# Unread 16-bit matmuls on TensorE while a norm or split is computed, at eleven places

## The chip, the cores and the metric

The program runs on one core of one Trainium2 chip. The metric is the device time of one execution in microseconds; before the change its median over 3 runs is 1797.18 us (1794.49 to 1797.65).

## The reference

The reference takes 256 nodes of 768 features and sends them through four layers. Each layer norms the nodes, adds the results of a graph step and of a mixing step, norms again and adds a feed-forward step:

```python
xn = _layernorm(x, axis=-1)
x = x + _L3_gnn_ref(xn, ...) + _L3_mix_ref(xn[None], ...)[0]
x = x + _L3_ffn_ref(_layernorm(x, axis=-1)[None], ...)[0]
```

The graph steps are a gated relational convolution (layer 0), a plain graph convolution (1), a two-level single-head graph attention (2) and a twelve-head graph attention (3). The mixing steps are four kinds of attention. The feed-forward steps are eight experts (layer 0), a routed softmax attention with a second norm (1), a gated softmax attention (2), and a softmax attention with eight adapters (3). What matters here is that every products stage follows a layer norm over 768 features, and that four of them also need their normed input split into two rounded parts, because they multiply in three passes of rounded 32-bit words.

## The kernel before

The kernel is one long program per engine. A `Lane` holds stages in order; each stage has a generator per engine (`t` TensorE, `v` VectorE, `a` ScalarE, `p` GpSimd, `s` and `l` the two DMA lists of SyncE), and `side_by_side` walks them. Where a segment has one lane (the lanes named start, main, main1, main2, main3), each engine simply gets the stages in the order in which they were made. Where a segment has two (graph and mix), their stages are interleaved by the stages' planned times. So TensorE's order is fixed when the program is built, and it executes it in order, waiting on semaphores.

A lane hands out the eight PSUM banks in turn (`lane.tile()`). A tile remembers the tile that had its bank before; `fill(pe, tile)` (L200 is the wait) makes TensorE wait until that one has been drained.

The stages around the change are these. `LayerNorm` (lines L692 to L701) works on VectorE with one small power on GpSimd (L641): statistics, their sums, then the scaled rows. `ToFeatures` (L570) waits for the norm, transposes the twelve 128x128 blocks of the normed rows on TensorE, two to a tile, six tiles, and VectorE copies each tile out (L2448, or with a scale and a bias L2464). `SplitActivation` (L324 on ScalarE, L331 on VectorE) makes the two rounded parts. `PanelParts` does the same for weight panels (L289 on ScalarE, L293 on GpSimd), with two buffers in turn. `LinearFeatures` (L423) and `LinearTokens` (L496) multiply by weight panels; where the parts are rounded they run the three passes L338, L339 and L340. `Logits` (L1406) is a set of 24 narrow matmuls of 8 or 14 columns. `TurnNarrow` (L1459) transposes something small, and `Adapters` (L2293) multiplies by the adapters' first matrices. `HeadNorm` (L2261 to L2268) is a norm per head, all on VectorE but for one power. In layer 0's graph stage, L834 multiplies 16-bit one-hot columns, 512 and 256 columns in turn.

`next_norm` (three calls, ahead of layers 1, 2 and 3) makes a norm and a `ToFeatures` after the layer before. `join` (three calls, in main, main2 and main3) adds the mixing result first where there is one, and then makes the same two stages; in all three the split and the logits follow.

Of the kernel before, what the change touches and what calls it, by code (L numbers as in the profile page):

```python
# [15 lines left out]
P = 128  # L16
# [191 lines left out]
class Stage:  # L208
# [3 lines left out]
    time = 5.0  # L212
# [2184 lines left out]

class Fetch(Stage):
# [48 lines left out]
def copy(dst):  # L2447
    return lambda eng, i, ps: eng.tensor_copy(dst[:, i, :], ps)  # L2448
# [14 lines left out]
def affine(k, dst, weight, bias):  # L2463
    return lambda eng, i, ps: eng.tensor_scalar(dst[:, i, :], ps, k.col(weight, i), k.col(bias, i), ALU.mult, ALU.add)  # L2464
# [27 lines left out]
def build(nc, x_in, src, dst, edge_type, panels, cols, rows, narrow, shorts, query_t, b2, rand, head_mats,  # L2492
          a_t, bm, bb, out, last_layer=3):
    with ExitStack() as ctx:
# [223 lines left out]
        def join(other, after, eps=1e-5):  # L2718

            if other is not None:  # L2720
                after = [Vector(S, lambda dve, step: dve.tensor_tensor(X, X, other, ALU.add), after=after).done]
            joined.append(after[-1])
            n = LayerNorm(S, k, X, XN, eps, small_g, after=after)
            joined_norms.append(n.done)
            return ToFeatures(S, k, XN, copy(XNT), after=[n.done])
# [33 lines left out]
        def next_norm(after):  # L2759
            n = LayerNorm(S, k, X, XN, 1e-5, small_g, after=after)  # L2760
            return ToFeatures(S, k, XN, copy(XNT), after=[n.done])

        if last_layer >= 1:
# [32 lines left out]
            nrm = LayerNorm(S, k, tok(3), tok(4), 1e-5, small_g, after=[hid.done])  # L2796
            nT = ToFeatures(S, k, tok(4), affine(k, fea(5), "g1", "gb1"), after=[nrm.done])
# [4 lines left out]
                                     later_buffers).parts  # L2802
            q1 = LinearFeatures(S, k, [(PANELS["l1_wq"], later_parts)], KC, plus_col(k, fea(6), "l1_bq"), "V",
# [41 lines left out]
            n2 = LayerNorm(S, k, tok(12), tok(13), 1e-5, small_g, after=[merged.done])  # L2845
            n2T = ToFeatures(S, k, tok(13), affine(k, fea(14), "g2", "gb2"), after=[n2.done])
# [13 lines left out]
        if last_layer >= 2:  # L2860
# [101 lines left out]
            for dst_, name, at in ((3, "l2_qb", 0), (4, "l2_kb", 2), (5, "l2_vb", 4)):  # L2962
                r_ = row(S, name)
                if dst_ == 4:
                    qkv2 = qkv2 + PanelParts(S, k, [PANELS["l2_qkv"] + i for i in (4, 5)], later_buffers,
                                             low_after=[normed2[0].done]).parts
                lin = LinearTokens(S, k, [(PANELS["l2_qkv"] + at, later_parts)], 2, plus_row(tok(dst_), r_),
# [16 lines left out]
        if last_layer >= 3:  # L2984
# [84 lines left out]
            comb3T = u(13)[0:EX, 0:N]  # L3069
            c3T = TurnNarrow(S, k, comb3, EX, comb3T, after=[cb3.done])  # L3070
# [168 lines left out]
```

## Time and profile before

| | |
|---|---|
| runs, median of 3 | 1797.18 us (1794.49 to 1797.65) |
| profiled execution, own time | 1796.67 us |
| its span, first to last instruction | 1794.5 us |
| mean granted TensorE clock | 0.904 |
| TensorE busy | 1541.6 us (86%), 6491 matmuls |
| VectorE busy | 990.1 us (55%) |
| ScalarE busy | 501.7 us (28%) |
| GpSimd busy | 521.1 us (29%) |

The span in 40 slices of 44.9 us, with the busy share in tenths, and the granted TensorE clock in tenths:

```profile
PE   6997978979998889979998959969977888678898
DVE  5521769881018489674435543743277746775325
PEclk9998998869999799989998679989978889779899
```

A busy TensorE is not one at its peak: matmuls are pipelined, and the clock that is granted is either full (1.00, which is 2.4 GHz) or half (0.50, 1.2 GHz). The main lanes begin at about 766 us; what lies ahead of that is layer 0's graph and mixing work.

### The profile page before, as it was taken

The page shows a single profiled execution, that of the slowest core. Times are in us where ns is not written, and L with a number is a line of the kernel's source. Part 1 is how long each engine was busy: PE and PEld are TensorE (multiplying, and loading weights), DVE is VectorE, ACT ScalarE, POOL GpSimd, SP SyncE. Part 2 cuts the span into 40 slices and gives each one's busy share as a digit, 9 for nine tenths or more (in the row PEclk, how much of TensorE's full clock was granted, in tenths as well). Part 3 has the DMA queues.
Part 4 walks back from the last instruction along what each step waited for, and adds up shares of the span by engine and source line. Part 5 has one row for each costly group of instructions (what it writes and reads, how often), then busy time and mean ns, then how long its engine had stood idle before and what let it go on. Part 6 is the DMA issues. An engine that isn't in the chain of part 4 may idle for free. (4 is left out here: it accounts for less than half of the span.)

```text
span 1794.5 us, 16721 instructions
## 1 busy us (share of the span) xinstructions
PE 1541.6 (86%) x6491; PEld 1135.6 (63%) x6495; DVE 990.1 (55%) x1570; ACT 501.7 (28%) x903; POOL 521.1 (29%) x158
## 2 busy tenths in 40 slices
PE   6997978979998889979998959969977888678898
PEld 3584645546766655769976847645746657456675
DVE  5521769881018489674435543743277746775325
ACT  0011784540028555344300022200121211321112
POOL 0000767860018478457500033000025100000320
PEclk9998998869999799989998679989978889779899
DMA  4424122404434135263403042033161014101300
GB/s 168 161 90 142 42 90 71 141 27 139 165 101 131 63 114 193 93 237 138 160 17 141 1 176 97 31 140 137 53 246 36 1 39 176 62 0 67 146 0 18
DMA packets 30462, 181.71 MB, mean 101 GB/s; under 512 B 4640, under 2 KB 5152, under 8 KB 13736
## 3 DMA queue, kind: packets, MB, share of 16 engines
q1 hardware_dynamic: 30384, 180.64, 28.0%
q8 instruction: 52, 0.85, 0.2%
q14 instruction: 26, 0.21, 0.0%
HBM read 167.25 MB, written 0.79 MB: 94 GB/s over the span
## 5 line engine op out<-in xcount | busy, mean ns | idle before, releaser
L496 PE MATMUL bank<-panel,arena 128*128 128x384 f32 x1392 | 468.5, 493 | 8.6 <-ACT arena L2488 4.6
L1070 POOL TENSOR_TENSOR arena<-arena 128x1536 f32<-128x1536 f32 (+1 forms) x96 | 322.2, 3374 | 317.0 <-ACT arena L1041 317.0
L496 PEld LDWEIGHTS bank<-panel,arena 128*128 128x128 f32 x1392 | 266.8, 193 | 188.1 <-issue 7.8
L423 PE MATMUL bank<-arena,panel 128*128 128x256 f32 x1116 | 265.4, 394 | 19.3 <-ACT arena L2488 14.9
L423 PEld LDWEIGHTS bank<-arena,panel 128*128 128x128 f32 x1116 | 219.1, 198 | 57.3 <-issue 13.3
L1041 ACT ACTIVATE arena<-bank 128x512 f32<-128x512 f32 x384 | 196.7, 613 | 149.5 <-PE bank L1005 124.1
L1088 DVE TENSOR_REDUCE arena<-arena 128x32 f32<-128x2048 f32 x96 | 219.4, 2286 | 4.3 <-POOL arena L1070 1.1
L641 POOL TENSOR_TENSOR small_g<-small_g,exponents 128x2 f32<-128x2 f32 (+1 forms) x12 | 15.3, 1275 | 642.6 <-DVE small_g L697 631.4
L1005 PE MATMUL bank<-gate_pairs,gate_stack 128*128 128x512 f32 x384 | 158.4, 505 | 31.3 <-ACT arena L1041 28.2
L1005 PEld LDWEIGHTS bank<-gate_pairs,gate_stack 128*128 128x128 f32 x384 | 78.5, 207 | 93.2 <-ACT arena L1041 62.4
L1106 DVE TENSOR_TENSOR arena<-arena,bank 128x512 f32<-128x512 f32 (+1 forms) x96 | 71.9, 748 | 99.5 <-ACT arena L1041 96.7
L293 POOL TENSOR_TENSOR later_weight_low<-panel,later_weight_high 128x2304 fp32r<-128x2304 f32 x18 | 93.9, 5225 | 75.5 <-ACT later_weight_high L289 69.4
L2452 DVE COPY arena<-bank 128x384 f32<-128x384 f32 x52 | 28.7, 556 | 145.8 <-PE bank L496 145.7
L2488 ACT ACTIVATE arena<-bank,cols 128x256 f32<-128x256 f32 x51 | 22.4, 472 | 289.6 <-PE bank L2626 202.5
L570 PE MATMUL bank<-ident,arena 128*128 128x128 f32 x156 | 34.8, 393 | 68.4 <-DVE arena L701 65.0
L293 POOL TENSOR_TENSOR weight_low<-panel,weight_high 128x2304 fp32r<-128x2304 f32 x16 | 83.9, 5246 | 24.9 <-ACT weight_high L289 23.4
L289 ACT ACTIVATE later_weight_high<-panel 128x2304 fp32r<-128x2304 f32 x18 | 37.9, 2124 | 150.8 <-PE bank L340 50.5
L570 PEld LDWEIGHTS bank<-ident,arena 128*128 128x128 f32 x156 | 28.0, 205 | 75.8 <-DVE arena L701 69.8
L2022 ACT ACTIVATE arena<-bank,small_g 128x256 f32<-128x256 f32 x28 | 11.7, 470 | 198.6 <-PE bank L1966 153.2
L1698 ACT ACTIVATE arena<-bank,small_m 128x256 f32<-128x256 f32 x72 | 33.4, 470 | 107.7 <-DVE small_m L1670 107.7
L2481 DVE TENSOR_TENSOR arena<-bank,arena 128x384 f32<-128x384 f32 x40 | 21.9, 555 | 73.0 <-PE bank L496 52.8
L338 PE MATMUL bank<-later_weight_high,later_input_high 128*128 128x384 f32 x120 | 43.0, 359 | 15.7 <-issue 11.6
(353 smaller groups left out, 2416.9 us busy)
## 6 DMA issues: line engine op xcount, KB each, us to landing
panel<-in_panels SPq DMA_DIRECT2D x128, 1152.0 KB, 6.3
row_pair<-in_rows SPq DMA_DIRECT2D x15, 384.0 KB, 8.7
row<-in_rows SPq DMA_DIRECT2D x12, 384.0 KB, 6.1
gate_stack<-node_high SPq DMA_DIRECT2D x16, 192.0 KB, 2.8
gate_stack<-node_low SPq DMA_DIRECT2D x16, 192.0 KB, 3.2
gate_stack<-query_high SPq DMA_DIRECT2D x32, 96.0 KB, 2.4
gate_stack<-query_low SPq DMA_DIRECT2D x32, 96.0 KB, 2.2
arena<-in_x SPq DMA_DIRECT2D x2, 768.0 KB, 5.5
```

The costliest lines, as they stand in the source:

```text
L289: act.activation(self.high, self.load.ap, ACT.Copy).then_inc(*self.high_ready.by)
L293: pool.tensor_tensor(self.low, self.load.ap, self.high, ALU.subtract).then_inc(*self.ready.by)
L338: pe.matmul(ps, still[0], moving[0], start=start, stop=False)
L423: mm = pe.matmul(ps, w[:, c, o * P:(o + 1) * P], x[:, c, :], start=start, stop=stop)
L496: mm = pe.matmul(ps, x[:, c, t * P:(t + 1) * P], w[:, c, :], start=start, stop=stop)
L570: mm = pe.transpose(tile.ps[:, t * P:(t + 1) * P], self.x[:, t, c * P:(c + 1) * P], self.k.ident)
L1005: pe.matmul(tile.ps, self.stacks[b % 2][:, h, c * P:(c + 1) * P], self.pairs[:, n * 512:(n + 1) * 512], start=True, stop=True).then_inc(*t ...
L1041: act.activation(z[:, n * NB // 2:(n + 1) * NB // 2, h * LH:(h + 1) * LH], tile.ps.rearrange("p (n l) -> p n l", l=LH), ACT.Sigmoid).then_ ...
L1070: pool.tensor_tensor(z, z, q, ALU.mult).then_inc(*self.multiplied[i].by)
L1088: dve.tensor_reduce(self.out[:, c, b * NB:(b + 1) * NB], z, AX.X, ALU.add).then_inc(*self.summed[i].by)
L1106: self.lane.step("V", dve, dve.tensor_tensor(z, z, q, ALU.mult))
L1698: ins = act.activation(self.probs[i % 3][:, t, :], self.score[i].ps[:, t * N:(t + 1) * N], ACT.Exp, bias=self.nmax[:, i, t:t + 1], scale=s ...
```

## The change

A new stage, `KeepWarm`, takes the next bank, waits until its former user has been drained, and issues n matmuls of 16-bit words into it: 128 rows, 128 columns of the identity's bits as the stationary operand, 512 moving columns out of the row of numbers 0 to 255 seen as 16-bit words. Each overwrites the one before, and nobody reads them. Its tile counts as drained when its predecessor in the bank was, so that the next user of the bank waits for nothing new. It waits for nothing else. It stands eleven times in the program: eight times between a norm and its `ToFeatures` (18 matmuls in main's `join` and in the three `next_norm`, 26 in the `join` of main2 and of main3, 36 after the double norm of main1, 26 before main1's `n2T`), once between main1's `ToFeatures` and the split products (30), once between the query and the key products of main2 (30), and once between main3's logits and the transpose of its gate weights (24). That is 270 matmuls.

```diff
+class KeepWarm(Stage):
+
+    time = 0.0
+
+    def __init__(self, lane, k, n):
+        super().__init__(lane)
+        self.k, self.n = k, n
+        self.tile = lane.tile()
+        self.tile.drained = self.tile.before.drained
+
+    def t(self, pe):
+        fill(pe, self.tile)
+        still, moving = self.k.ident.bitcast(BF16)[:, 0:P], self.k.iota.bitcast(BF16)
+        for i in range(self.n):
+            mm = pe.matmul(self.tile.ps, still, moving, start=True, stop=True)
+        mm.then_inc(*self.tile.filled.by)
+        yield 0.0
...
@@ join
             joined_norms.append(n.done)
+            KeepWarm(S, k, 18 if other is None else 26)
             return ToFeatures(S, k, XN, copy(XNT), after=[n.done])
@@ next_norm
             n = LayerNorm(S, k, X, XN, 1e-5, small_g, after=after)
+            KeepWarm(S, k, 18)
@@ main1
             nrm = LayerNorm(S, k, tok(3), tok(4), 1e-5, small_g, after=[hid.done])
+            KeepWarm(S, k, 36)
...
                                      later_buffers).parts
+            KeepWarm(S, k, 30)
             q1 = LinearFeatures(S, k, [(PANELS["l1_wq"], later_parts)], KC, plus_col(k, fea(6), "l1_bq"), "V",
...
             n2 = LayerNorm(S, k, tok(12), tok(13), 1e-5, small_g, after=[merged.done])
+            KeepWarm(S, k, 26)
@@ main2, in the loop over query, key and value
+                if dst_ == 4:
+                    KeepWarm(S, k, 30)
                 lin = LinearTokens(S, k, [(PANELS["l2_qkv"] + at, later_parts)], 2, plus_row(tok(dst_), r_),
@@ main3
             comb3T = u(13)[0:EX, 0:N]
+            KeepWarm(S, k, 24)
             c3T = TurnNarrow(S, k, comb3, EX, comb3T, after=[cb3.done])
```

## Rows read from the trace of the kernel before

**Rows 1.** All cores: span and mean granted TensorE clock.

```profile
core 0: 1794.5 us, clock 0.904
```

**Rows 2.** The page's busy time, and TensorE's longest waits (us, times, longest).

```profile
PE 1541.6 (86%) x6491; PEld 1135.6 (63%) x6495; DVE 990.1 (55%) x1570; ACT 501.7 (28%) x903; POOL 521.1 (29%) x158
...
PE bank L570 <- DVE arena L701: 65.0, 10, 9.9
```

**Rows 3.** Timeline, layer 2's norm: start, us, engine, line, [idle before <-releaser].

```profile
1205.13 2.82 PE L570 MATMUL bank<-ident,arena 128*128 128x128 f32 x12 [5.23 <-DVE arena L701]
1205.93 2.49 DVE L2448 COPY arena<-bank 128x256 f32<-128x256 f32 x6 [0.85 <-PE bank L570]
```

**Rows 4.** Stretches: busy PE, PEld, DVE, ACT, POOL; granted clock, DMA share, GB/s.

```profile
899.47:902.74 3.27, 2.82 (x12) 2.42 (x12) 2.47 (x6) 0.00 (x0) 0.00 (x0) 0.50 0.05 20
902.74:904.00 1.26, 1.19 (x6) 1.06 (x7) 0.04 (x2) 0.00 (x0) 0.00 (x0) 1.00 0.00 0
...
1208.47:1213.34 4.87, 4.87 (x8) 2.75 (x9) 0.83 (x2) 0.00 (x0) 0.00 (x0) 0.50 0.69 275
1463.05:1468.27 5.22, 0.00 (x1) 0.00 (x1) 4.22 (x10) 0.00 (x0) 0.70 (x1) 0.78 0.00 0
...
1471.70:1476.17 4.47, 4.47 (x11) 3.57 (x12) 1.23 (x4) 0.00 (x0) 0.00 (x0) 0.50 0.00 0
```

**Rows 5.** Timeline of the unread matmuls' nearest kind, at half and at full clock.

```profile
18.38 4.57 PE L834 MATMUL bank<-arena 128*128 128x512 bf16 x16 [5.73 <-DVE arena L763]
...
30.75 2.55 PE L834 MATMUL bank<-arena 128*128 128x256 bf16 x15
```

**Rows 6.** Timeline, the norms of main2's join and of main1.

```profile
1335.93 2.82 PE L570 MATMUL bank<-ident,arena 128*128 128x128 f32 x12 [7.08 <-DVE arena L701]
...
1048.62 2.82 PE L570 MATMUL bank<-ident,arena 128*128 128x128 f32 x12 [9.87 <-DVE arena L701]
```

**Rows 7.** Timeline, two transposes at full clock and the copy after them.

```profile
1679.26 0.44 PE L1459 MATMUL bank<-ident,arena 128*128 128x128 f32 x2 [1.05 <-DVE arena L2306]
...
1679.81 0.42 DVE L1465 TENSOR_SCALAR arena<-bank 128x256 f32<-128x256 f32 x1 [0.60 <-PE bank L1459]
```

**Rows 8.** Stretches behind layer 2's start, and TensorE's part in layer 3's DMA issues.

```profile
1216.00:1312.00 96.00, 95.88 (x356) 64.63 (x356) 32.28 (x51) 10.67 (x20) 0.00 (x0) 1.00 0.26 93
...
SPq L248 <- PE bank L2092: 41.3, 1, 41.3
```

**Rows 9.** Timeline, main3's logits and adapters, and the adapters' kind at full clock.

```profile
1660.26 5.29 PE L1406 MATMUL bank<-narrow,arena 128*128 128x8 f32 x24 [0.52 <-DVE arena L2448]
...
1672.99 0.59 PE L1459 MATMUL bank<-ident,arena 128*8 128x128 f32 x2 [7.44 <-DVE arena L3065]
1673.38 4.84 PE L2293 MATMUL bank<-row_pair,arena 128*128 128x128 f32 x24
...
1484.43 1.50 PE L2092 MATMUL bank<-row_pair,arena 128*128 128x128 f32 x12
```

**Rows 10.** Stretches: main's logits and first products, main1's split products, two gaps.

```profile
776.44:786.67 10.23, 6.94 (x32) 6.45 (x30) 9.24 (x8) 3.25 (x4) 10.23 (x3) 0.50 0.86 355
787.02:790.10 3.08, 3.08 (x14) 3.08 (x15) 3.08 (x1) 0.00 (x0) 3.08 (x1) 0.50 0.99 329
1060.33:1063.16 2.83, 2.83 (x13) 2.83 (x14) 0.00 (x0) 0.00 (x0) 0.00 (x0) 0.50 0.94 319
1402.56:1404.43 1.87, 0.00 (x0) 0.00 (x0) 1.83 (x3) 0.00 (x0) 0.00 (x0) 1.00 0.00 0
1408.07:1413.00 4.93, 1.71 (x9) 1.64 (x9) 3.13 (x7) 0.00 (x0) 0.00 (x0) 0.83 0.00 0
```

**Rows 11.** Timeline, main2: key products' start, what follows their end, key drains.

```profile
1364.33 0.41 PE L338 MATMUL bank<-later_weight_high,later_input_high 128*128 128x384 f32 x1 [1.31 <-issue]
...
1377.16 2.12 ACT L289 ACTIVATE later_weight_high<-panel 128x2304 fp32r<-128x2304 f32 x1 [4.11 <-PE bank L340]
...
1382.17 1.95 DVE L2477 TENSOR_TENSOR arena<-bank,row_pair 128x384 f32<-128x384 f32 x4
```

## The prediction

> **What bounds the kernel now.** I read the clock first: one core, 1794.5 us, a mean granted TensorE clock of 0.904 [rows 1]. A mean c over stretches at 1.00 and 0.50 means that 2(1 - c) of the span, here 0.192 or 345 us, was at half. Then the page and TensorE's waits: it is busy for 1541.6 us, and its longest wait in total is that of the transposes L570 for the normed rows L701, 65.0 us in ten waits, eight of them in the part that the change touches [rows 2]. The timeline shows one of them: TensorE idle for 5.23 us, then twelve transposes in 2.82 us, the first copy 0.80 us after their start (1205.93 - 1205.13), six copies in 2.49 us, and only then products, at about 1208.47 [rows 3]. The table by stretches tells what the clock does there. In the 5.22 us ahead of layer 3's transposes its mean is 0.78, so it fell 2.9 us into the gap; layer 1's transposes run at 0.50, layer 2's first products for 4.87 us at 0.50, layer 3's for 4.47 us, while layer 1's products find 1.00 at once [rows 4]. So TensorE pays twice: it idles behind VectorE, which no matmul can shorten, and then it works at half speed for a while. Only the second is for the change to win, and only where TensorE sets the pace.
>
> **What the unread matmuls cost.** L834 alternates 512 and 256 columns of 16-bit words. At full clock fifteen or sixteen take 2.55 us; sixteen have 8 x 768 = 6144 columns, 2.56 us at 2.4 columns per ns. At half they would take twice that; the stretch at 18.38 us takes 4.57 us and speeds up at its end [rows 5]. So one of 512 columns is worth 0.216 us at full clock and 0.427 at half, and its weight load is hidden. 18, 26, 30 and 36 of them are 3.9, 5.6, 6.5 and 7.8 us at full clock. They begin as soon as TensorE has ended the stage before, as their bank was drained long ago or within the drains now going on (at most 1 us), and at all eight norms the clock is still full then. The shortest gaps are 5.2 us for 18 [rows 3, 4], 7.08 for 26 and 9.87 for 36 [rows 6]: they end 1.3, 1.5 and 2.1 us ahead of the transposes and delay nothing.
>
> **Transposes at full clock: 8 x 0.25 = 2.0 us.** The copies are VectorE's, 2.49 / 6 = 0.41 us each, against 2.82 / 6 = 0.47 us per pair of transposes, so VectorE paces them either way, and only the first copy comes earlier: 0.80 us after the start at half, 0.55 at full (1679.81 - 1679.26, two transposes) [rows 3, 7]. Bounds: 0 if the clock has fallen, 0.35 each if each later pair counts too. I take 0.25.
>
> **First products of layers 2 and 3: 2.4 + 2.2 = 4.6 us.** 4.87 and 4.47 us at half need half of that at full [rows 4]. Behind them TensorE is the pace: after layer 2's start it is busy for 95.88 of 96.00 us, and in layer 3 the DMA queue itself waited 41.3 us for L2092, work of TensorE in the same stretch, before it could load the row on which the edge scores wait [rows 8]. So the gain goes through. Layer 1 and main1's second norm gain only their 0.25, as the clock came back before their products. Bounds: 0, and 4.6.
>
> **Adapters of main3: 2.1 us.** The 24 matmuls at this place follow the logits, which end near 1665.5 us [rows 9]; TensorE then idles for 7.44 us behind VectorE. Narrow logits don't raise the clock: in main it stays at 0.50 for 10.2 us around them [rows 10]. So here the unread matmuls start at half. Products that start so get the full clock after 2.8 us (main1), 3.1 (main) or 4.9 (layer 2) [rows 4, 10]; up to 12 of the 24 then go at half, and they end between 1672.0 and 1673.2, against 1672.99 for the transposes behind them: 0 to 0.2 us late. What follows runs at full clock: 24 adapter matmuls 4.84 us now, 24 x 1.34 / 12 + 0.2 = 2.9 at full (L2092 has the same shape, 12 in 1.50 us with its tail of 0.16) [rows 9], so 1.9 us, and 0.2 more on the two transposes ahead. All of it lies between VectorE's last gate instruction and the query products. Bounds: -2.8 (all 24 at half, 10.2 us, ending 1675.8) and +2.2.
>
> **Main1's split: 0.** The 30 start after the transposes, near 1050.2, and end at 1056.7; the products start at 1060.3, 3.6 us later. Two rows frame such a gap: after 1.87 us the clock is still full, and in the stretch with the 3.2 us gap ending at 1411.3 its mean of 0.83 puts the fall right at its end (1.00 for 3.2 us, 0.50 for 1.7) [rows 10]. So I expect it to fall shortly before or after the products start. Then they are cold for about as long as now (2.83 us, 1.4 us of loss). Bounds: +1.4 (stays full) and -1.5 (cold for 5.8 us). I take 0.
>
> **Key products of main2: 0, but hidden narrowly.** Here the gap is not the long one. The query products end at 1363.0 and the key products start 1.3 us later [rows 11]; 30 unread ones hold TensorE until 1369.5, so the key products are 5.2 us late and end at 1382.3 instead of 1377.1. Their drains come behind the query's head norm in VectorE's order, four from 1382.17 on at 0.49 us each; the fourth starts at 1383.6, 1.3 us after the last product would be there [rows 11]. The value products wait for the same norm and for the split of their panels. Cover gone, it would cost up to 5.2 us. The value products stay cold behind a gap of 5 us, and they have 2 us of slack to the end of the key's norm. I take 0, bounds -1.5 and 0.
>
> **Main's and main2's queries: 0.** After their transposes come 3 us with logits and then an idle wait for the split, so their products start cold as now. By how long is not in step with the work: stretches of 2.8 to 5.6 us stand in this trace. Such places shift by chance when all ahead moves, each by up to 1.5 us either way.
>
> **The sum.** 2.0 + 4.6 + 2.1 = 8.7 us; less 0.5 for the chance that the clock falls at one of layers 2 and 3 all the same: 8.2 us. Against the profiled execution's own 1796.67 us that is 1788.5; it lies 0.5 under the median, so 1789.0.
>
> **A rule against it.** Layer 1's transposes begin at half clock, nothing else runs, and 3.3 us later it is full [rows 4]: on this trace transposes count as work. The Trainium skill (TensorE: Matmul & The Clock Gate, Part 4, PE-mode transpose) says that the full clock doesn't engage for transposes, as they don't count as busy in the same way. By that rule the 1.3 us behind the unread matmuls and the 3.3 us until the products are one idle stretch, and the first products start cold.
>
> **The rivals.** (a) The clock falls between the unread matmuls and the first products of layers 2 and 3. For it: 1.3 + 3.3 = 4.6 us lie between with only 1.3 us of transposes in them, and it fell 2.9 us into an idle gap [rows 4]. Against: the same transposes raised it. The 4.6 us and half of the 2.0 are lost: 1797.2 - 3.1 = 1794.1. (b) The gains are real but a wait behind takes them: the graph attention of layer 3 is paced by VectorE, and panels may land late. Against: rows 8. Only the transposes and the adapters count, less a microsecond of other phases: 1795. (c) Slower: unread matmuls don't hold the clock at all. It falls about 3.4 us in, the rest go at 0.427 us, and they end behind what they should cover. 16 pass at full; then 26 take 7.7 us (0.6 late, three times), 36 take 12.0 (2.1 late), main1's 30 all at half 12.8 (about 4 late), main2's 30 take 9.4 (key products 8.2 late, 1.6 of it seen), main3's 24 10.2 (2.8 late): 12.3 us in all, 1809.5. It decides from the point where a filler ends later than its gap, 7.08 us for 26. Against: L834, of the same kind, speeds up while it runs alone [rows 5]. (d) The better side: main1's split stays full too and chance falls well: 1786.
>
> **Chances.** Forecast 0.68 (its own range 1786.5 to 1792), (a) 0.14, (b) 0.07, (c) 0.05, (d) 0.06. A measurement of this kernel tells about 0.2%, 3.6 us, from no change, so faster means under 1793.6: all of the forecast and (d) and a third of (a), less a margin for the gaps in the sum: 0.78. Slower is (c), 0.05; the rest, 0.17, is the same. The range that holds 8 in 10 reaches from (d) to behind (a) and (b): 1785 to 1796.
>
> **What would show it.** In the changed profile: mean clock up by 0.01 or more; transposes of all eight norms at 1.5 us instead of 2.82; layers 2 and 3's first products at 1.00; adapters near 2.9 us; key products starting near 6.5 us behind the query's, attention no later than now against the key's norm; main1's split products cold for about 3 us. Unread matmuls at 0.427 us behind a norm, or transposes that start late, would prove it wrong, and so would first products at 0.50 in layers 2 and 3.

## The result, and the profile after

The changed kernel takes 1784.08 us (median of four runs, 1783.23 to 1787.32) against 1796.22 for the kernel before beside it: a ratio of 0.9936, 95% interval 0.9919 to 0.9953, 12.1 us less. The forecast was 8.2 us less, 1789.0, with a range from 1785 to 1796: the direction is right, the time lies 0.9 us under the range. Against the 1797.18 from which the forecast was counted it is 13.1 us less. A second measurement of the same kernel (run e8_after below) gave 1783.98 and 0.9933 [0.9920, 0.9946], so the miss is no slip of one measurement.

The cores' line of the changed kernel, and after it the busy times of its page (us, share of the span, instructions):

```profile
core 0: 1782.5 us, clock 0.925
```

```profile
PE 1577.9 (89%) x6750; PEld 1138.3 (64%) x6765; DVE 987.1 (55%) x1570; ACT 501.8 (28%) x903; POOL 521.5 (29%) x158
```

The mean clock rose by 0.021 against [rows 1]: 2 x (1 - 0.925) x 1782.5 = 267 us at half, 78 less than before. TensorE is busy for 36 us more than in [rows 2], though the kernel is 12 us faster. The groups of lines say why (busy us, mean ns | idle before, and its releaser): 61.7 us of its work is unread.

```profile
L2412 PE MATMUL bank<-iota,ident 128*128 128x512 bf16 x259 | 61.7, 397 | 0.9 <-issue 0.5
...
L570 PE MATMUL bank<-ident,arena 128*128 128x128 f32 x156 | 24.6, 303 | 28.4 <-DVE arena L701 25.0 <-DVE arena L2496 1.9 <-ACT arena L2487 1.3
```

The wait of the transposes for the norm, 65.0 us before [rows 2], is 25.0. That is not where the time came from: the norms are no shorter, the wait is only filled.

Layer 2's norm in the timeline of the changed kernel, to be laid beside [rows 3]:

```profile
1194.93 3.83 PE L2412 MATMUL bank<-iota,ident 128*128 128x512 bf16 x17
...
1200.11 1.53 PE L570 MATMUL bank<-ident,arena 128*128 128x128 f32 x12 [1.35 <-DVE arena L701]
1200.65 2.08 DVE L2467 COPY arena<-bank 128x256 f32<-128x256 f32 x6 [0.60 <-PE bank L570]
```

The 18 (17 are recorded) end 1.35 us ahead of the transposes, these take 1.53 us instead of 2.82, the first copy comes 0.54 us behind their start instead of 0.80, and the six copies take 2.08 us instead of 2.49. In stretches (duration, busy PE, PEld, DVE, ACT, POOL, clock, DMA share, GB/s): layer 1's transposes, layer 2's first products, layer 3's, and main1's first split products, to be laid beside [rows 4, 10]:

```profile
897.57:899.10 1.53, 1.52 (x12) 1.29 (x12) 0.99 (x3) 0.00 (x0) 0.00 (x0) 1.00 0.00 0
...
1202.79:1207.65 4.86, 4.86 (x15) 2.95 (x16) 1.39 (x3) 0.00 (x0) 0.00 (x0) 1.00 0.80 331
1465.49:1469.95 4.46, 4.46 (x24) 4.02 (x25) 2.16 (x6) 0.00 (x0) 0.00 (x0) 1.00 0.00 0
1058.12:1060.95 2.83, 2.83 (x23) 2.83 (x24) 0.37 (x1) 0.00 (x0) 0.00 (x0) 1.00 0.89 313
```

All at 1.00: in 4.86 us layer 2 now gets through 15 products instead of 8. (Below, warm is at full clock and cold at half.)

**Where the 12 us came from.** I took landmarks that both timelines have, instructions whose start is set by the work ahead, and subtracted. All numbers are us from the span's start.

| landmark | before | after | difference | gained since the last |
|---|---|---|---|---|
| main's first split product | 787.02 | 785.11 | -1.91 | 1.91 |
| main1's first split product | 1060.33 | 1058.12 | -2.21 | 0.30 |
| main1's attention | 1103.96 | 1100.51 | -3.45 | 1.24 |
| layer 2's transposes | 1205.13 | 1200.11 | -5.02 | 1.57 |
| main2's first split product | 1347.66 | 1339.24 | -8.42 | 3.40 |
| main2's attention | 1411.30 | 1402.63 | -8.67 | 0.25 |
| layer 3's transposes | 1468.27 | 1462.81 | -5.46 | -3.21 |
| first panel split of main3's join (L293) | 1656.99 | 1647.16 | -9.83 | 4.37 |
| main3's first split product | 1679.46 | 1667.44 | -12.02 | 2.19 |
| end | 1794.5 | 1782.5 | -12.0 | 0 |

Two things stand out at once. The first row, 1.91 us, is there already at the transposes of main's join (775.28 and 773.36), and nothing of the change but a group that fills an idle wait lies ahead of them. And main2's attention loses 3.21 us.

### The profile page after: what moved, and what is told of

The parts are those of the page before. It is cut to its first block and busy times, and to the rows that moved or that the text cites. A ratio compares the mean times of both kernels' runs of the same rounds, so it can differ in the third digit from the quotient of the medians.

```text
span 1782.5 us, 17250 instructions
## 1 busy us (share of the span) xinstructions
PE 1577.9 (89%) x6750; PEld 1138.3 (64%) x6765; DVE 987.1 (55%) x1570; ACT 501.8 (28%) x903; POOL 521.5 (29%) x158
## 5 line engine op out<-in xcount | busy, mean ns | idle before, releaser
L423 PE MATMUL bank<-arena,panel 128*128 128x256 f32 x1116 | 260.7, 389 | 21.8 <-ACT arena L2507 14.9
L293 POOL TENSOR_TENSOR later_weight_low<-panel,later_weight_high 128x2304 fp32r<-128x2304 f32 x18 | 93.8, 5221 | 72.0 <-ACT later_weight_high L289 65.8
L293 POOL TENSOR_TENSOR weight_low<-panel,weight_high 128x2304 fp32r<-128x2304 f32 x16 | 83.9, 5248 | 24.9 <-ACT weight_high L289 23.4
L2412 PE MATMUL bank<-iota,ident 128*128 128x512 bf16 x259 | 61.7, 397 | 0.9 <-issue 0.5
L2479 DVE TENSOR_SCALAR arena<-bank,cols 128x256 f32<-128x256 f32 x36 | 17.1, 482 | 60.2 <-PE bank L3107 34.9
```

What stands on the lines that cost most here:

```text
L293: pool.tensor_tensor(self.low, self.load.ap, self.high, ALU.subtract).then_inc(*self.ready.by)
L423: mm = pe.matmul(ps, w[:, c, o * P:(o + 1) * P], x[:, c, :], start=start, stop=stop)
L2412: mm = pe.matmul(self.tile.ps, still, moving, start=True, stop=True)
```

## The experiments

Four groups were measured each beside its own runs of the kernel before: e1 to e4, e5 to e8, e9 to e12, f1 to f4. Ratios are to it, with 95% intervals; times of different groups compare to 1 or 2 us only, as the kernel before had medians from 1794.7 to 1797.2 in them.

**e1_layers_only and e2_joins_only: parts of the change alone.** Of the eleven places of KeepWarm, e1 keeps the three of next_norm, e2 the three of join.

```
 def next_norm(after):          # e1 keeps this one,
     KeepWarm(S, k, 18)
 def join(other, after, ...):   # e2 this one
     KeepWarm(S, k, 18 if other is None else 26)
```

> Only the three unread groups of 18 ahead of layers 1, 2 and 3. My theory (a ledger of the two traces, place by place): the three norms give 0.55 us each, the first products of layers 2 and 3 give 2.5 and 2.4 us: 6.5 us below the kernel before, ratio 0.9964, about 1790. Rival, the places lean on one another (the clock's falls later in the kernel are set by where all ahead of them ends, so the rest of the twelve microseconds is chance): the three places give the same 6.5 us locally, but the total lies anywhere from 3 to 10 us below. In the profile either way: the transposes of layers 1, 2 and 3 in 1.53 us, the first products of layers 2 and 3 at 1.00.

Measured: 0.9975 [0.9966, 0.9983], 1791.5, 4.5 us less. The profile has the transposes in 1.53 us and the first products of layers 2 and 3 at full, as expected. Its landmarks show the loss too: from main2's attention to layer 3's transposes 60.2 us, against 57.0 before and 60.2 in the changed kernel. So the local gains are real and the rest of the kernel answers to them. From layer 2's transposes to main2's join e1 takes 127.6 us, against 130.8 before and 127.4 in the changed kernel: that gain goes through. Layer 3's does not come out so clearly. Its 2.93 us (transposes and first products) still stand 30 us later in e1 and in both profiles of the changed kernel. Then 24 products take longer in e1 than in the changed kernel:

```profile
1499.87 7.90 PE L423 MATMUL bank<-arena,panel 128*128 128x256 f32 x24
```

```profile
1495.88 5.35 PE L423 MATMUL bank<-arena,panel 128*128 128x256 f32 x24
```

The granted clock is 0.67 over e1's. From layer 3's transposes to main3's join it is 187.6 us in e1, 188.7 before, and 184.3 and 182.4 in the two profiles of the changed kernel. The profiled run is also the slowest of e1's eleven: from main's first split product to the end it is only 0.6 us shorter than the kernel before, so this trace does not show where the 4.5 us of the medians lie.

> Only the three unread groups of the joins (18 ahead of main, 26 ahead of main2 and main3). My theory: the transposes end 1.3 us earlier, and nothing follows from it, because the split of the activation (L331) ends 0.81 us behind GpSimd's second panel split (L293), which starts with the norm's own end: the distance from the first of these L293 to the first product stays at 11.65 us, and the time is that of the kernel before within chance (ratio 1.000, plus or minus 0.001). Rival, my prediction's working: 0.25 us per norm goes through, three times, 0.75 us. Second rival, the clock carries over: the logits' 24 matmuls take 2.85 to 3.6 us in place of 5.3 and something behind them gains.

Measured: 0.9988 [0.9980, 0.9997], 1794.2. The trace decides: from main's first split product to the end it takes 1791.1 - 783.57 = 1007.5 us, and before 1794.5 - 787.02 = 1007.5. All the ways between the landmarks of the table behind it agree with the kernel before to 0.1 us, and from the transposes of main's join to the first split product both take 11.7 us. So in the profile the joins' groups are worth nothing; the ratio misses the expected interval by 0.0002. What e2's profile is faster by, 3.4 us, lies in layer 0, ahead of the joins, where its program is that of the kernel before.

**f3_no_join_fill: the same from the other side.** The changed kernel without the joins' groups.

> The changed kernel without the groups of 18, 26 and 26 ahead of the joins' transposes. Theory: they are worth nothing by themselves, as the split products start 11.65 us behind the start of GpSimd's first panel split with and without them; so 1784 plus or minus 1. Rival: they are worth the 1.8 us by which the kernel with these three alone came out faster than the one before: 1785.8. In the profile: transposes of the joins in 2.82 us, the distance 11.65 us in both.

Measured: 0.9955 [0.9942, 0.9968], 1788.1, where the changed kernel had 0.9933, so it lies even beyond the rival's 1785.8. That speaks for the rival by the number, but not by the place. Main2's join in this kernel:

```profile
1328.29 2.82 PE L570 MATMUL bank<-ident,arena 128*128 128x128 f32 x12 [7.09 <-DVE arena L701]
1328.37 10.78 POOL L293 TENSOR_TENSOR later_weight_low<-panel,later_weight_high 128x2304 fp32r<-128x2304 f32 x2 [1.44 <-DVE arena L701]
...
1332.55 7.41 DVE L331 TENSOR_TENSOR later_input_low<-arena,later_input_high 128x768 fp32r<-128x768 f32 x2 [0.98 <-ACT later_input_high L324]
...
1340.02 0.69 PE L338 MATMUL bank<-later_weight_high,later_input_high 128*128 128x384 f32 x1 [5.54 <-DVE later_input_low L331]
```

and in the changed kernel, with the group:

```profile
1327.53 1.53 PE L570 MATMUL bank<-ident,arena 128*128 128x128 f32 x12 [1.48 <-DVE arena L701]
1327.61 10.77 POOL L293 TENSOR_TENSOR later_weight_low<-panel,later_weight_high 128x2304 fp32r<-128x2304 f32 x2 [1.44 <-DVE arena L701]
...
1331.13 8.05 DVE L331 TENSOR_TENSOR later_input_low<-arena,later_input_high 128x768 fp32r<-128x768 f32 x2 [0.98 <-ACT later_input_high L324]
...
1339.24 0.69 PE L338 MATMUL bank<-later_weight_high,later_input_high 128*128 128x384 f32 x1 [6.18 <-DVE later_input_low L331]
```

VectorE's split L331 starts 0.66 us sooner behind the norm, takes 0.64 us longer, and the first product comes 11.65 us (1340.02 - 1328.37) and 11.63 us behind the start of GpSimd's L293. The gain of the transposes is taken back on the spot. So 4 us of the median stay unexplained by this place. The intervals of the two ratios, of different groups, touch at 0.9942 to 0.9946. Against e8's profile, 2.2 of the 5.3 us are there by main's first split product, and 3.0 lie between layer 3's transposes and main3's join (185.4 against 182.4). f2, which lacks another group, also comes out 4 us above, with the same 185.4 us there, and the changed kernel was not measured beside them. Whether the joins' groups are worth something in the medians stays open.

**f4_late_low: what sets the start of the split products.**

```
 qkv2 = PanelParts(..., after=[joined[-1]],
-                  low_after=[joined_norms[-1]]).parts
+                  low_after=[t2b.done]).parts
```

> The changed kernel with GpSimd's panel splits (L293) of main2 waiting for the transposes' copies in place of the norm, 2.6 us later; VectorE's split of the activation (L331) could start as early as before. Theory, L331 can only run between GpSimd's L293 and ends 0.81 us behind the second of them: the first of L331 still starts 0.95 us behind the last copy's ScalarE part but takes 4 to 5 us, and the split products of main2 start 2.6 us later than in the changed kernel, 9.7 + 2.6 us behind the copies' end. Rival: L331 has its own 1.5 to 2 us if GpSimd starts later, and the products wait for L293 alone, so the products come 2.6 us later too but L331's two instructions end 2 us or more ahead of them.

Measured once, 1786.7. The same three lines of its timeline:

```profile
1332.42 10.75 POOL L293 TENSOR_TENSOR later_weight_low<-panel,later_weight_high 128x2304 fp32r<-128x2304 f32 x2 [4.12 <-issue]
1333.27 10.72 DVE L331 TENSOR_TENSOR later_input_low<-arena,later_input_high 128x768 fp32r<-128x768 f32 x2 [0.98 <-ACT later_input_high L324]
...
1344.04 0.69 PE L338 MATMUL bank<-later_weight_high,later_input_high 128*128 128x384 f32 x1 [8.85 <-DVE later_input_low L331]
```

VectorE's two instructions need 10.72 us instead of 8.05, nothing of them was changed, and they end at 1343.99, 0.82 us behind GpSimd's (1343.17). The distance from L293 to the product is 11.62 us again. This is the theory: beside L293 VectorE's L331 is held up, each L331 ends 0.81 or 0.82 us behind an L293, and GpSimd's start, that is the norm's end, sets the products. GpSimd's pair takes as long as before (10.75 and 10.77 us). The rival, L331 in its own time, is out.

**e4_narrow: the clock, or something else of the change.**

```
-        ... self.k.iota.bitcast(BF16)
+        ... self.k.iota.bitcast(BF16)[:, 0:8]     # and 8 columns of the bank
```

> All eleven groups with as many matmuls, but 8 columns each in place of 512, so that TensorE is hardly busy. If the gain is TensorE's clock alone, it goes: transposes 2.82 us, the first products of layers 2 and 3 at half for 4 to 5 us, mean clock 0.904, and the time is that of the kernel before, ratio 1.000 plus or minus 0.0015. If something else of the change made the kernel faster (other banks in turn, instructions or weights there earlier, the load on the queue), part of the 12 us stays. If narrow matmuls hold the clock as well as wide ones, all of it stays, ratio 0.993.

Measured: 0.9998 [0.9988, 1.0007], 1795.05, and the clock is back at 0.904. Its stretches, the transposes of layer 2 and its first products:

```profile
1204.04:1206.86 2.82, 2.82 (x12) 2.42 (x12) 2.02 (x5) 0.00 (x0) 0.00 (x0) 0.50 1.03 435
1207.38:1212.25 4.87, 4.87 (x8) 2.73 (x9) 0.83 (x2) 0.00 (x0) 0.00 (x0) 0.50 0.75 283
```

The times and clocks are those of [rows 3, 4] to the hundredth, and from main's split products to the end it takes 1793.4 - 785.91 = 1007.5 us again. The same instructions in the same places with the same waits, only short, do nothing: the gain is the clock. It also bears on the first row of the table: in layer 0 this kernel was 1.1 us ahead of the profile before without any clock held.

**e5_nine: how close the group must come.** 9 in place of 18 in next_norm.

> The changed kernel with 9 in place of 18 unread matmuls ahead of layers 1, 2 and 3, so that they end 3.3 us ahead of the transposes instead of 1.35. My theory: the clock falls in a gap of that length in part of the cases and then the first products of layers 2 and 3 are cold again for some microseconds: 2 to 6 us above the changed kernel, 1786 to 1790. Rival: half as many do as well, because the clock stays for longer than the gap: same time as the changed kernel, within 1 us, and all three transposes in 1.53 us.

Measured: 0.9977 [0.9967, 0.9986], 1792.0, 8 us above the changed kernel and 2 beyond what I expected. Layer 2's transposes and first products, and layer 3's:

```profile
1203.00:1204.95 1.95, 1.95 (x12) 1.54 (x12) 1.41 (x5) 0.00 (x0) 0.00 (x0) 0.74 1.01 430
1205.68:1210.90 5.22, 5.22 (x9) 2.88 (x10) 0.83 (x2) 0.00 (x0) 0.00 (x0) 0.51 0.80 317
1468.24:1473.70 5.46, 5.46 (x14) 4.38 (x15) 1.32 (x4) 0.00 (x0) 0.00 (x0) 0.51 0.01 3
```

With 3.3 us idle between layer 2's group and its transposes the clock falls in them, and the products are as cold as with no group at all. Layer 2's way to main2's join is 130.3 us, against 130.8 before and 127.4 in the changed kernel. So 9 in place of 18 lose nearly all of this place's gain; where between 1.35 and 3.3 us the limit lies was not measured. The 8 us are not all from here: by the profiles it is 6.9 us from main's first split product to the end, of which 2.9 are layer 2's, 1.4 layer 3's and 2.0 the adapters', and main1's attention loses 3.2 while main2's wins 3.2.

**e3_no_split_fill: main1's split, my term of 0.** The changed kernel without the 30 there.

> The changed kernel without the 30 unread matmuls at main1's split. My theory: they are what kept the first split products of main1 at full clock; without them these start at half as in the kernel before, cold for 1.4 to 4 us, and the time is 0.7 to 2 us above the changed kernel, about 1785.5, ratio 0.9940 to the kernel before. Rival (my prediction's step): they change nothing there, since the clock would fall in the gap just as well with them, and the gain of 1.2 us at this place was chance: same time as the changed kernel, ratio 0.9933.

Measured: 0.9948 [0.9934, 0.9962], 1786.7, 2.7 us above the changed kernel. Its split products in two stretches, and then the changed kernel's stretches from the end of main1's transposes to its split products, with the 30 in the first two:

```profile
1059.21:1062.35 3.14, 3.14 (x14) 3.14 (x15) 0.00 (x0) 0.00 (x0) 0.00 (x0) 0.50 0.97 340
1062.35:1066.00 3.65, 3.65 (x33) 3.65 (x32) 0.97 (x2) 0.00 (x0) 0.00 (x0) 1.00 0.09 35
```

```profile
1047.92:1051.00 3.08, 2.86 (x8) 1.16 (x8) 2.10 (x6) 1.22 (x2) 3.08 (x1) 0.50 0.17 69
1051.00:1056.08 5.08, 5.08 (x24) 2.10 (x22) 5.08 (x2) 0.35 (x1) 5.08 (x2) 1.00 0.67 241
1056.08:1058.12 2.04, 0.00 (x0) 0.00 (x1) 1.99 (x1) 0.00 (x0) 1.17 (x1) 1.00 0.42 170
```

From main's first split product to main1's attention e3 takes 316.77 us, as the kernel before (316.94), and the changed kernel 315.40. From there to main1's next transposes it is 75.8 us in e3, 75.7 before and 74.4 in the changed kernel. The other profiles bear this out. From main1's first split product to its attention, and from there on, the five without the 30 at full width take 43.6 to 43.8 us and 75.7 to 75.8; those with them take 42.4 and 74.4, except that e5 takes 77.6 for the second, and that the kernels with groups inside the attention take 72.8. So the 30 are worth 1.4 and 1.4 us here, and the rival, my prediction's step, falls. That the sum is near the 2.7 of the medians is luck: behind these two places e3's profile, a run of 1789.6, wins 4.0 us at main2's attention and loses 5.3 elsewhere.

**e8_after: what repeats.** The changed kernel unchanged.

> The changed kernel once more, as the measure for the three beside it: 1784 to 1786, ratio 0.9935. Its second profile also separates what belongs to the change from what belongs to the moment: my theory is that the eight short transposes, the first products of layers 2 and 3 at full clock and main1's split products come back at the same places with the same size, within 0.3 us each, while layer 0, the adapters and the first steps of the two attentions differ from the first profile by 1 to 3 us either way. The rival: everything repeats, the loss of 3.2 us at main2's attention too.

Here my theory did badly and the rival well. The way from main's to main1's attention is 315.41 us (315.40 in the first profile; 315.37 and 315.39 in f3 and f2, which are the same program there but for main's norm), main2's attention to layer 3's transposes is 60.2 us in all four. What I had called chance comes back here to the hundredth. Only two places differ between the two profiles: layer 0 (1.4 us) and layer 3 with main3 behind it (1.9 us one way and 1.6 the other). But it is not fixed in general. f4's program is that of the changed kernel up to main2, and yet its profile takes 115.7 us from main's first split product to layer 1's transposes, where the changed kernel takes 112.5 in both. The clock fell in f4 in work in which it had stayed up; f4, then the changed kernel, from the same place on:

```profile
793.82:813.82 20.00, 19.45 (x105) 16.93 (x104) 8.67 (x11) 7.67 (x7) 10.21 (x2) 0.83 0.33 119
```

```profile
795.11:815.11 20.00, 19.45 (x131) 17.80 (x131) 9.70 (x11) 7.69 (x7) 13.39 (x3) 1.00 0.34 119
```

**f2_no_adapter_fill: the adapters, my term of 2.1.**

> The changed kernel without the 24 unread matmuls ahead of main3's adapters. My prediction's step: they are worth 2.1 us, so 1786 and the adapters in 4.84 us. Theory now: the adapters were at full in two of nine profiles that have these 24 (the changed kernel's first and the one with 14 ahead of main2's attention; an earlier count of mine left one cold profile out), so they are worth about 0.5 us in the median: 1784.0 to 1785.0, and the adapters as cold as in seven of the nine, 4.3 to 4.8 us.

Measured: 0.9957 [0.9942, 0.9972], 1788.4. From the narrow transposes L1459 to the first split product it takes 1671.09 - 1664.62 = 6.47 us without the group, as before. With the 24 it takes 4.30 in the first profile and 5.93 in e8. Their stretches, first the changed kernel's logits, group and adapters, then e8's group, the gap behind it and the adapters:

```profile
1650.00:1653.28 3.28, 3.28 (x24) 3.24 (x25) 2.58 (x2) 1.32 (x2) 3.28 (x2) 0.77 1.03 433
1653.52:1661.15 7.63, 7.63 (x23) 2.79 (x22) 6.97 (x12) 0.21 (x1) 4.41 (x1) 0.67 1.02 417
1663.36:1666.20 2.84, 2.84 (x26) 2.65 (x24) 0.41 (x1) 0.00 (x0) 0.00 (x0) 1.00 0.88 353
```

```profile
1649.35:1656.17 6.82, 6.81 (x23) 2.54 (x22) 6.68 (x6) 0.00 (x0) 5.27 (x1) 0.75 1.02 417
1656.17:1659.80 3.63, 0.00 (x0) 0.00 (x0) 2.77 (x16) 0.21 (x1) 0.00 (x0) 1.00 1.01 424
1660.04:1664.51 4.47, 4.47 (x26) 4.28 (x24) 0.41 (x1) 0.00 (x0) 0.00 (x0) 0.62 0.51 205
```

Eleven profiles of this study have the 24. The way is 4.30 us in three of them and 5.76 to 6.45 in eight, 5.63 in the mean: the term is 0.84 us on average, and 2.17 in the pair that I was to forecast. The expectation of half a microsecond is near for the place. That the median moved by 4 us, outside what was expected, this doesn't explain, as with f3: at the first panel split of main3's join, ahead of the group, this run is already 4.8 us behind e8.

**e6_attention: the loss at main2's attention.**

```
+            KeepWarm(S, k, 14)
             att2 = SoftmaxAttention(
```

> The changed kernel with 14 more unread matmuls between the transposes of main2's key and its attention, where TensorE idles for 3.23 us. Theory: the 3.2 us that main2's attention lost in the changed kernel's profile are the clock: it starts at half there, and each step of two heads then takes 4.75 us instead of 2.51, since the chain of TensorE and VectorE sets the step. With the group there the attention starts at full, 7 to 10 us less than the changed kernel's profile at this place and about 5 less than the kernel before; median 1777 to 1780. Rival: the attention's start is paced by VectorE's reductions, the clock costs 1 us at most, and the group ends late: same or 1 us slower.

Measured: 0.9919 [0.9905, 0.9932], 1781.6; by the profile 6.2 us less at the place (11.19 us in place of 17.42 up to the same transposes), of which 3.7 were lost again behind main3's attention's start. Both are short of what was expected (7 to 10 us at the place, a median of 1777 to 1780). The attention's start in the kernel before, the changed kernel and e6:

```profile
1411.32:1421.56 10.24, 8.77 (x27) 6.34 (x28) 6.61 (x22) 3.90 (x16) 0.00 (x0) 0.50 0.00 0
```

```profile
1402.63:1419.65 17.02, 15.55 (x43) 10.57 (x44) 9.39 (x29) 5.75 (x22) 0.00 (x0) 0.50 0.00 0
```

```profile
1402.21:1413.40 11.19, 8.84 (x44) 6.06 (x44) 9.29 (x29) 5.62 (x22) 0.00 (x0) 1.00 0.00 0
```

43 matmuls take 17.02 us at half and 44 take 11.19 at full, where VectorE, busy for 9.29 of them, sets the pace. The changed kernel stays at half for 17 us there where the kernel before had 10.2; that makes up the 3.21 us of the table.

**e7_all_gaps, e10_first_step, e11_splits_too, e12_adapters32, e9_codes1: other gaps.** e7 adds to e6 12 and 18 unread matmuls behind the logits of main and main2. e10 adds to e6 8 in the attention's first step, e11 has both, e12 is e6 with 32 for 24 ahead of the adapters.

```
                 fill(pe, tile)
+                if h == 0:
+                    for _ in range(8):        # e10: unread, ahead of the wait
+                        pe.matmul(tile.ps, self.k.ident.bitcast(BF16)[:, 0:P], self.k.iota.bitcast(BF16),
+                                  start=True, stop=True)
                 pe.wait_ge(*self.normed[h].at)
```

> As the last one, and 12 more unread matmuls behind the logits of main and 18 behind those of main2, where TensorE idles for 5.5 and 6.2 us until the split is ready. Theory: the first split products of main and main2, cold for 3 and 5.3 us in the changed kernel, start at full: 1.5 and 2.6 us less, so 1773 to 1777. Rival: as the groups start at half in one case or both, the clock is not back in time, or the groups end late: 0 to 2 us above the last one.

Measured: 0.9949 [0.9934, 0.9964], 1788.7, though its profile is a run of 1783.1. The expected 1773 to 1777 is missed by far. The split products gained 1.3 us in main and 2.4 in main2, but main's gain was lost again within its own products (112.7 us from the first of them to layer 1's transposes, 112.5 in e6), and most of e6's gain at main2's attention was gone (58.5 us up to layer 3's transposes, against 54.0 in e6 and 60.2 in the changed kernel).

> As the version with 14 unread matmuls ahead of main2's attention, and 8 more of them in the first step of each of the three attentions, where TensorE idles for 2.0 to 2.3 us between the first scores and the first transposes. Theory: it is this gap in which the clock falls at the attentions of main1 and main3 too (3.4 us at half in main1, 13.7 us in main3 in that version's profile); closed, the three attentions run at full: 3 to 6 us below that version's 1781.6. Rival: the clock has fallen ahead of the gap (0.85 us idle behind VectorE's drain, scores of 64 rows), then the 8 go at 0.43 us, end 1.1 us late, and it is 1 to 2 us slower.

Measured: 0.9906 [0.9891, 0.9921], 1778.8: 2.9 us under e6, just short of what was expected.

> The last one with the 12 and 18 behind the logits of main and main2 as well. The version that had them without the first-step groups came out at 1788.7, 7 us above the one without, though the split products of both gained 1.3 and 2.6 us in its profile: my theory is that the 4 us shift put main2's attention where its first gap loses the clock, which the first-step groups now close: 1774 to 1777, and a narrow spread over the runs. Rival: the groups behind the logits cost by themselves, in runs other than the profiled one, by ending late: 3 us or more above the last one.

Measured: 0.9887 [0.9869, 0.9905], 1775.3. It is 3.4 us under e10 and 13 under e7: with the first steps closed the splits' groups pay.

> The version with 14 ahead of main2's attention, and 32 in place of 24 unread matmuls ahead of main3's adapters. Five profiles so far have this group of 24 in them: the adapters ran at full in two of them (2.84 us) and were cold for 3.2 to 3.9 us in the other three (4.3 to 4.7 us), each time the group had ended 2.0 to 5.4 us ahead of the transposes behind it. Theory: 8 more shorten this gap by 1.7 us at full; the adapters are then at full in nearly every case, 0.5 to 1 us better than the 1781.6 of that version in the median. Rival: what the clock does there is not in step with the gap, no gain; and where all 32 go at half they end late, 1 to 2 us worse.

The count there is wrong: six profiles had the 24 by then, and four of them were cold. Measured: 0.9914 [0.9899, 0.9929], 1780.5, 1.2 us under e6; the adapters took 2.85 us at 1.00, and the way to the split product 4.30 us.

e9 puts 16 ahead of the sparse codes' steps of layer 1, and one in each of the ten half-steps:

```
+                fill(pe, tile)
+                for i in range(1):                                         # e9
+                    pe.matmul(tile.ps, still, moving, start=True, stop=True)
                 pe.wait_ge(*code.at)
-                fill(pe, tile)
```

> The changed kernel with unread matmuls in the sparse codes of layer 1: 16 ahead of the first of the ten half-steps, where TensorE idles for 4 us, and one of 512 columns in each half-step ahead of its wait. In the changed kernel the ten half-steps run at half, 2.56 us each, TensorE busy nearly throughout and VectorE waiting 1.0 us of each for it. Theory: 12 matmuls of 64 columns don't keep the full clock; with the wide ones it holds, a half-step takes VectorE's 1.5 to 1.6 us, and 8 to 10 us go: 1774 to 1776. Rival: the wide ones don't suffice either; then each adds 0.43 us on TensorE's path at half, 4 us slower: 1788.

Measured: 0.9899 [0.9881, 0.9916], 1777.0, 7 us under the changed kernel; by the profiles it is 10.4 us from layer 1's transposes to main1's. The half-steps of the changed kernel, then of e9:

```profile
985.76:1011.44 25.68, 25.18 (x117) 25.00 (x118) 16.37 (x33) 0.00 (x0) 0.00 (x0) 0.50 0.00 1
```

```profile
990.48:1006.30 15.82, 15.82 (x130) 14.20 (x128) 14.67 (x30) 0.00 (x0) 0.00 (x0) 1.00 0.00 0
```

TensorE is busy for 25.18 of 25.68 us in the first, and the clock doesn't rise in any of them. In e9 it is full for all 15.82 us. Whether that takes the 16 ahead, the one in each half-step or both, no run tells apart.

**f1_all: all of them together.**

> All added groups together: the changed kernel, 12 and 18 behind the logits of main and main2, 14 ahead of main2's attention, 8 in the first step of each attention, the groups in the sparse codes, and 36 in place of 24 ahead of the adapters. Theory (each closes a gap of its own): from the 1775.3 of the version with splits and first steps, less 7 for the codes and 1 for the adapters: 1766 to 1769, ratio 0.984. Rival, gains eat each other because what the clock does behind each place moves: 1770 to 1775.

Measured: 0.9832 [0.9816, 0.9848], 1766.4, mean clock 0.943. That is what was expected if the gains add up; it is 18 us under the changed kernel and 31 under the one before.

## Why the prediction was right, and where it was wrong

- **The mechanism: right.** Rows and e4 agree: the clock alone is the gain.
- **The groups delay nothing: right.** They end 1.35, 1.48 and 2.10 us ahead of the transposes; forecast 1.3, 1.5 and 2.1.
- **Transposes, 8 x 0.25 = 2.0: the sum near, both factors wrong.** I let VectorE pace the copies at 0.41 us each. At full clock they go at 0.35 (2.08 / 6), so 2.49 / 6 was TensorE's pace, and a norm gives 0.55 us, beyond even my upper bound of 0.35. But the three joins and main1's double norm give it back, as L331 is tied to GpSimd, which I didn't look at: what follows a step that gets shorter was costed by its length, not by what else it waits for. Four places remain: layers 2 and 3 with 0.55 each, layer 1, of whose 0.65 only 0.32 arrive at main1's transposes, and main1's second norm with 0.25, as its copies have a scale and a bias and take 2.80 us in both kernels. Together 1.7 us.
- **First products of layers 2 and 3, 4.6: right at the place, and shown to go through for layer 2.** 2.51 and 2.38 us at the first waits of VectorE behind them. Layer 2's is still there at main2's join in every profile with the group at full length. Layer 3's can't be followed so far: up to main3's join the profiles with warm first products take 182 to 188 us, e5 with cold ones 185.7.
- **Adapters, 2.1: hit by chance.** 2.17 in the profiled pair, 0.84 on average over eleven profiles. I took the logits as proof that the group starts at half. They had been cold because the transposes ahead of them were; behind warm ones they stay warm for some or all of their length (2.85 or 3.51 us instead of 5.29), the group then ends sooner, and the gap behind it is open again. The gap's length is not the whole of it: in e6 the group ends 2.01 us ahead and the adapters are warm, in e7 it ends 2.04 us ahead and they take 4.45 us.
- **Main1's split, 0: the step that failed.** It measured 1.23 us there and 1.31 more at the attention behind it, 2.5 in all, and e3, without the 30, loses both. I had the clock full at the start of the 30 and falling behind them. In the trace it falls at the end of the transposes; the 30 start at half, it is back 3.1 us later, and it lasts over the 2.04 us to the products. The row for the upper end, +1.4, was in my hands, and I set the middle.
- **Key products of main2, 0: right, though no run leaves this group out.** They start 6.14 us behind the query's end (forecast near 6.5), and the way from the split products to the attention is 63.4 us against 63.6.
- **Places by chance, 0 in sum: wrong in size.** Layer 0 -1.9, main2's attention +3.2, layer 3 behind its first products -1.4, smaller ones -0.6: -0.7 us in sum, but up to 3.2 in one place, where I had allowed 1.5. The first is no part of the change as far as the runs tell (-1.1 in e4 and -3.4 in e2 too). Main2's loss comes back in e8, e1, f2 and f3, but not in e3, e5, e9 or f4. The 0.5 us taken off for a fall in layers 2 and 3 wasn't needed.
- **The sum.** 1.7 + 4.9 + 2.2 + 2.5 = 11.3, and 0.7: 12.0, where I had 8.2. Most of the difference is main1's split. The range ended just beyond rival (d), main1's split staying full, which I had at +1.4 and not at 2.5; that the other places came out near zero in sum is luck.
- **The rivals.** (a) is out: the products found 1.00 behind 1.35 us idle and the short transposes. (b) is out for layer 2 and open for layer 3, as said above; its own time was also added up wrongly, as 1797.2 less 4.1 and with the microsecond put back is 1794.1 and not 1795. (c) is out by the 0.22 us of each unread matmul behind a norm (3.83 / 17). Its 3.4 us until the fall stand beside no row; in the kernel before, the 5.23 us idle ahead of layer 2's transposes have a mean clock of 0.81, so there it fell 3.2 us in. The rule weighed with (a), of the Trainium skill (TensorE: Matmul & The Clock Gate, Part 4, PE-mode transpose), would have the transposes count as little as a wait. This trace doesn't agree with it: the twelve of layer 1 and of layer 2 ran at 1.00 in 1.53 us, and in the kernel before TensorE ran nothing but transposes in the 3.27 us at 0.50 behind which the clock was full [rows 4]. The stretches behind the group don't decide it alone, as in e5 the clock fell amid the transposes behind 3.29 us of true idleness.

## What to carry to other kernels

Where TensorE waits and then sets the pace, fill the wait with wide unread matmuls up to a microsecond or so before the work comes: of layer 2's 2.5 us at the products, 9 that ended 3.3 us early won nothing and 18 that ended 1.35 us early won all. Look for such places by the granted clock of stretches in which TensorE is busy, not by its waits; the largest one here (10 us in the sparse codes) had hardly a wait inside it. Judge a group by its landmarks in the trace and all of them together by the median, since the clock's falls behind it move too, by up to 4 us either way, and since one profile need not be the median run. Ask of a shortened step what else its successor waits for.

## What was not expected of the hardware

In the sparse codes TensorE was busy for 25.18 of 25.68 us with matmuls of 64 columns, and the granted clock was 0.50 all the while; in e9, with 16 unread matmuls of 512 columns ahead and one in each half-step, it was 1.00 for all 15.82 us. VectorE's subtraction L331, of one size, takes anything from 1.4 to 5.8 us beside a running GpSimd subtraction L293, and ends 0.8 us behind one of them also where L293 starts 2.7 us later (f4). And behind layer 0 the clock often falls at the same places of the work: the way from main's first split product to main1's attention takes 315.37 to 315.41 us in four profiles, and all of what follows agrees to 0.1 us between the kernel before, e2 and e4. But f4 shows that it need not, and the way up to main's split products varies from 783.6 to 788.0 us over the profiles; what moves layer 0 stays open.
